# Two attention passes over graph edges: fewer semaphore waits in VectorE's loop body, another order of TensorE's sums, four PSUM banks for them

## The diff under test

The wait on earlier sums in `select`, those on `tops_flipped` in `run_tops`, on `top_done` in `set_ends`, the two on `edge_done`, and those on `scale_set` and `weight_set` are left out of VectorE's code. `kept_max` becomes one run of 2 x 8 + 1 places, so that its first place is copied in every second slot. The copy of `known` moves from the head of the slot behind `part[0]`, and `set_ends` moves behind `select`. TensorE runs `sum_step(0)` to `sum_step(3)` ahead of `flip_tops`, where two stood behind it. The turned ends move into bank 0, beside the turned scores, and bank 1 becomes a fourth bank of sums.

```diff
--- before.py
+++ after.py
@@ -885,7 +885,7 @@
         run_top = take(heads * P)[0:GS]
         run_ends = take(G4).rearrange("p (h j) -> p h j", h=heads)
         run_max = take(2 * heads * (GS + 1)).rearrange("p (r h j) -> p r h j", r=2, h=heads)
-        kept_max = take(2 * heads * (GS + 1)).rearrange("p (r h j) -> p r h j", r=2, h=heads)
+        kept_max = take(heads * (2 * GS + 1)).rearrange("p (h j) -> p h j", h=heads)
         known = take(6 * G4).bitcast(BF16).rearrange("p (r i j n) -> p r i j n", r=2, i=3, j=GS)
         scale = take(RING * G4).rearrange("p (r j h) -> p r j h", r=RING, j=GS)
         lifted, slope, drop_a, drop, term, term_s, gap, gap_c, weight = (edge[:, n] for n in range(9))
@@ -895,12 +895,12 @@
     idx_ring = core.idx_ring
 
     el_turned = core.bank(0, heads * P)[0:GS, :]
-    ends_turned = core.bank(1, G4).rearrange("p (h j) -> p h j", h=heads)
+    ends_turned = core.bank(0)[:, 2 * P:2 * P + G4].rearrange("p (h j) -> p h j", h=heads)
     top = core.bank(2, G4).rearrange("p (j h) -> p j h", j=GS)
     edge_parts = core.bank(4, GS * 6 * heads).rearrange("p (j i n) -> p j i n", j=GS, i=3)
     iota_ps = core.bank(3, P)
 
-    sum_banks = (5, 6, 7)
+    sum_banks = (1, 5, 6, 7)
 
     def sums(j):
         return core.bank(sum_banks[j % len(sum_banks)], heads * unit)
@@ -968,7 +968,6 @@
             def select(g, q, t):
 
 
-                ge(dve, sums_done[GS - 1], g - RING + 1)
                 nc.vector.tensor_tensor(
                     pick[:, q], iota_ps.unsqueeze(1).to_broadcast([P, GS, P]),
                     core.step_dst[:, cols(g, GS)].unsqueeze(2).to_broadcast([P, GS, P]), ALU.is_equal)\
@@ -978,14 +977,12 @@
 
                 dve.wait_ge(el_flipped, g + 1)
                 dve.wait_ge(reset_in[c % 2], (t * (RING // 2) + c // 2 + 1) * 16 * heads)
-                ge(dve, tops_flipped, g)
                 nc.vector.tensor_tensor_scan(run_top, reset_ring[:, c % 2], el_turned, 0.0, ALU.add, ALU.max)\
                     .then_inc(tops_run, 1)
 
             def set_ends(g):
 
                 dve.wait_ge(tops_flipped, g + 1)
-                ge(dve, top_done, g)
                 nc.vector.scalar_tensor_tensor(
                     run_ends, ends_turned, core.low[:, 1:2],
                     core.step_last[:, cols(g, GS)].unsqueeze(1).to_broadcast([P, heads, GS]), ALU.add, ALU.mult)\
@@ -1029,11 +1026,8 @@
                         select(s + 1, (c + 1) % RING, turn(t, c, -1, RING))
                     return
                 if mid:
-
-                    ge(dve, edge_done, s - 2)
-                    nc.vector.tensor_copy(known[:, r, :, :, 0:heads].rearrange("p i j h -> p i h j"),
-                                          core.er_parts[:, :, 0:heads, cols(gm, GS)])
-                    nc.vector.tensor_copy(kept_max[:, r, :, 0:1], kept_max[:, 1 - r, :, GS:GS + 1])
+                    if r == 0:
+                        nc.vector.tensor_copy(kept_max[:, :, 0:1], kept_max[:, :, 2 * GS:2 * GS + 1])
 
                     dve.wait_ge(top_done, s)
                     nc.vector.scalar_tensor_tensor(
@@ -1042,7 +1036,6 @@
                 if in_range(s, 0, NG):
 
                     dve.wait_ge(dl_in[c % 2], (t * (RING // 2) + c // 2 + 1) * 16)
-                    ge(dve, edge_done, s - 1)
                     nc.vector.tensor_scalar(pick_t[:, c % 2].rearrange("p j e -> p (j e)"), dl_ring[:, c % 2],
                                             core.part[:, 0:1], None, ALU.is_equal).then_inc(dl_free, 1)
                 if mid:
@@ -1065,21 +1058,23 @@
                 if mid:
                     dve.wait_ge(run_set, s * heads)
                     nc.vector.tensor_copy(part[0], now).then_inc(part_set, 1)
-                if in_range(s, 0, NG):
-                    set_ends(s)
                 if mid:
+                    nc.vector.tensor_copy(known[:, r, :, :, 0:heads].rearrange("p i j h -> p i h j"),
+                                          core.er_parts[:, :, 0:heads, cols(gm, GS)])
                     dve.wait_ge(part_set, s)
                     nc.vector.tensor_tensor(part[1], now, part[0], ALU.subtract).then_inc(max_set, 1)
                 if new:
                     select(s + 1, (c + 1) % RING, turn(t, c, -1, RING))
+                if in_range(s, 0, NG):
+                    set_ends(s)
                 if mid:
+                    kept = kept_max[:, :, r * GS + 1:(r + 1) * GS + 1]
                     dve.wait_ge(max_set, s)
-                    nc.vector.tensor_tensor(kept_max[:, r, :, 1:GS + 1], part[0], part[1], ALU.add)\
-                        .then_inc(kept_set, 1)
+                    nc.vector.tensor_tensor(kept, part[0], part[1], ALU.add).then_inc(kept_set, 1)
                 add(0)
                 if mid:
                     dve.wait_ge(kept_set, s)
-                    nc.vector.tensor_tensor(drop_a.rearrange("p j h -> p h j"), kept_max[:, r, :, 0:GS],
+                    nc.vector.tensor_tensor(drop_a.rearrange("p j h -> p h j"), kept_max[:, :, r * GS:(r + 1) * GS],
                                             reset.unsqueeze(1).to_broadcast([P, heads, GS]), ALU.add)\
                         .then_inc(drop_set, 1)
 
@@ -1090,10 +1085,8 @@
                 if mid:
 
                     dve.wait_ge(drop_set, s)
-
-                    ge(dve, scale_set, s - 1)
                     nc.vector.tensor_tensor(drop.rearrange("p j h -> p h j"), drop_a.rearrange("p j h -> p h j"),
-                                            kept_max[:, r, :, 1:GS + 1], ALU.subtract).then_inc(fall_set, 1)
+                                            kept, ALU.subtract).then_inc(fall_set, 1)
 
                     dve.wait_ge(edge_whole, s)
                     nc.vector.tensor_tensor(term, ring[:, (c - 1) % RING, :, el0:el0 + heads],
@@ -1111,9 +1104,6 @@
                 add(4)
                 if mid:
                     dve.wait_ge(edge_read, s)
-
-                    ge(dve, weight_set, s - 1)
-
                     nc.vector.tensor_scalar(gap_c, gap, 30.0, None, ALU.min).then_inc(gap_set, 1)
                 for j in range(5, GS):
                     add(j)
@@ -1178,11 +1168,11 @@
                     return
                 if in_range(s, 0, NG):
                     flip_el(s, c, t)
+                if old:
+                    for j in range(4):
+                        sum_step(j)
                 if in_range(s, 0, NG):
                     flip_tops(s)
-                if old:
-                    for j in range(2):
-                        sum_step(j)
                 if mid:
 
                     pe.wait_ge(max_set, s)
@@ -1194,7 +1184,7 @@
                                                 start=True, stop=True)
                     last.then_inc(edge_done, 1)
                 if old:
-                    for j in range(2, 6):
+                    for j in range(4, 6):
                         sum_step(j)
                 if in_range(s, 0, NG):
                     spread_ends(s, c)
```

## The computation

```python
def gat_layer(x, W, a_l, a_r, b, src, dst, num_nodes):
    heads, d = a_l.shape
    z = (x @ W).reshape(num_nodes, heads, d)
    el = jnp.einsum('nhd,hd->nh', z, a_l)
    er = jnp.einsum('nhd,hd->nh', z, a_r)
    e = el[src] + er[dst]
    e = jnp.where(e > 0, e, NEG_SLOPE * e)
    m = jax.ops.segment_max(e, dst, num_segments=num_nodes)
    ex = jnp.exp(e - m[dst])
    s = jax.ops.segment_sum(ex, dst, num_segments=num_nodes)
    alpha = ex / s[dst]
    msg = z[src] * alpha[:, :, None]
    out = jax.ops.segment_sum(msg, dst, num_segments=num_nodes)
    return out + b[None, :, :]
h = gat_layer(node_feats, W1, al1, ar1, b1, src, dst, N)   # 2 heads of 128
h = jax.nn.relu(h.reshape(N, HEADS * HID))
out = gat_layer(h, W2, al2, ar2, b2, src, dst, N)          # 1 head of 256
```

## Where the time went without the edit

| what | value |
|---|---|
| median of three runs | 5739.85 us |
| the profiled execution's own time | 5720.62 us |
| its span | 5718.8 us |
| PE busy | 3908.5 us (68%) |
| DVE busy | 3647.2 us (64%) |
| POOL busy | 3500.6 us (61%) |
| ACT busy | 1374.1 us (24%) |
| mean granted TensorE clock | 0.797 |

### Its profile

The page is one execution under the profiler, slowest core; times in us unless marked ns, Lnnn a source line. Parts: engine busy times, 40 slices in busy tenths (PEclk is TensorE's granted clock), DMA queues, the critical chain, the costliest instruction groups (busy, mean ns, idle before and its releaser), DMA issues. The chain is left out here.

```text
span 5718.8 us, 81597 instructions
## 1 busy us (share of the span) xinstructions
PE 3908.5 (68%) x16968; PEld 2903.7 (51%) x16968; DVE 3647.2 (64%) x11135; ACT 1374.1 (24%) x4355; POOL 3500.6 (61%) x3698
## 2 busy tenths in 40 slices
PE   1577776677767778777488766666667566666667
PEld 0355555555546666666344644444455444444445
DVE  5577777777757777777677665555554455555556
ACT  0144444444423333333222000000002100000004
POOL 1176666666347777777422277777773677777762
PEclk9877777777877777777688888878888777877779
DMA  1344444444234444444400633333332333333332
GB/s 47 106 125 116 119 116 115 119 115 114 82 108 131 131 129 127 129 128 129 127 10 13 169 105 105 105 105 105 105 105 74 110 105 105 105 105 105 105 91 93
DMA packets 292787, 605.59 MB, mean 106 GB/s; under 512 B 73991, under 2 KB 150549, under 8 KB 292582
## 3 DMA queue, kind: packets, MB, share of 16 engines
q0 software_dynamic: 169600, 466.20, 29.6%
q1 hardware_dynamic: 105846, 121.87, 7.1%
q10 hardware_dynamic: 17136, 15.63, 0.8%
HBM read 556.75 MB, written 46.67 MB: 106 GB/s over the span
## 5 line engine op out<-in xcount | busy, mean ns | idle before, releaser
L945 POOL DMA_INDIRECT work<-rows_gat,idx_ring x1760 | 1670.9, 949 | 980.5 <-issue 495.5
L1839 POOL DMA_INDIRECT work<-rows_gin,gin_idx x1764 | 1670.9, 947 | 787.9 <-issue 776.4
L1957 PE MATMUL psum<-work,hot 128*128 128x257 f32 (+1 forms) x3528 | 1262.8, 521 | 796.8 <-DMA work<-rows_gin,gin_idx 394.7
L1957 PEld LDWEIGHTS psum<-work,hot 128*128 128x128 f32 x3528 | 884.7, 266 | 1142.8 <-issue 562.4
L1898 DVE SCALAR_TENSOR_TENSOR arena<-arena,step_same,psum 128x257 f32 (+1 forms) x1764 | 849.8, 482 | 951.9 <-PE psum L1957 738.6
L1169 PE MATMUL psum<-arena,hot 128*128 128x258 f32 (+1 forms) x3520 | 1359.5, 532 | 16.4 <-DVE arena L1021 13.8
L1021 DVE SCALAR_TENSOR_TENSOR arena<-arena,psum 128x129 f32 (+1 forms) x2640 | 950.1, 391 | 451.1 <-PE psum L1169 388.5
L1169 PEld LDWEIGHTS psum<-arena,hot 128*128 128x128 f32 x3520 | 836.9, 261 | 242.0 <-DVE arena L1021 93.4
L1230 ACT ACTIVATE arena<-work,arena 128x129 f32<-128x129 f32 (+1 forms) x2640 | 891.4, 424 | 11.1
L1155 PEld LDWEIGHTS psum<-arena,hot 128*128 128x128 f32 x3520 | 445.8, 198 | 17.8 <-issue 1.0
L1146 PE MATMUL psum<-ident,arena 8*128 8x8 f32 x330 | 55.8, 216 | 570.4 <-DVE arena L982 570.4
(11 more groups left out here) (305 smaller groups left out, 3768.6 us busy)
## 6 DMA issues: line engine op xcount, KB each, us to landing
arena<-dl_rows SPq DMA_DIRECT2D x220, 256.0 KB
work<-rows_gin,gin_idx POOLq DMA_INDIRECT x1764, 2.8
work<-rows_gat,idx_ring POOLq DMA_INDIRECT x1760
rows_gat<-work SPq DMA_DIRECT2D x49, 130.0 KB, 1.9
rows_gat<-work SPq DMA_DIRECT2D x49, 129.0 KB, 2.2
rows_gin<-arena ACTq DMA_DIRECT2D x49, 128.5 KB, 3.6
x_rows<-arena ACTq DMA_DIRECT2D x49, 128.0 KB, 2.4
work<-x_rows SPq DMA_DIRECT2D x49, 128.0 KB, 3.7
```

The source lines that it names most:

```text
L945: nc.gpsimd.indirect_dma_start(ring[:, c, j], None, table, bass.IndirectOffsetOnAxis(ap=idx_ring[:, c, j:j + 1], axis=0)).then_inc(rows_in ...
L1839: nc.gpsimd.indirect_dma_start(ring[:, c, j], None, table, bass.IndirectOffsetOnAxis(ap=idx_ring[:, c, j:j + 1], axis=0)).then_inc(rows_in ...
L1957: nc.tensor.matmul(sums(j), pick[:, c % 2, j], ring[:, c, j], start=True, stop=True)\
```

## A guess before measuring

With TensorE's idle time filled, GpSimd was taken to set the pace, 9.9 and 9.8 us a slot. First pass 155 us less plus second pass about 25 us less made 180 us: 5560 us, between 5520 and 5675 us.

## Timing with the edit

Change in run time: +0.67%.

The changed kernel takes 5770.64 us (median of 8 runs, 5758.62 to 5791.55), the kernel before 5736.78 us (median of 8 runs). The ratio is 1.0067, with a 95% interval of 1.0047 to 1.0088: slower by 0.7%, where 5560 us was predicted. The profiled execution took 5768.47 us.

The account below looks back on a forecast made before the run.

Parts of the forecast that it names:

- The new order fills TensorE's idle time with four sums: TensorE's wait for VectorE's scan, 3.3 us a first-pass slot, would be filled with four sums; the order alone gives some 80 us.
- The pace that GpSimd sets: GpSimd's busy time plus own issue gaps: a floor of 9.9 us a slot in the first pass, 9.8 in the second.
- the 25 us of the second pass: Second pass: slots go from about 10.2 to 10.0 us, 110 x 0.2, about 25 us less.
- The body then fits: First-pass loop: without seven waits a slot the body is held and VectorE's 4.4 us a turn go; up to 120 us, 0.65.
- the case that the body is still fetched every turn: First-pass loop still fetched each turn: the order alone gives some 80 us, kernel about 5660 us.
- The strongest way to a slower kernel: VectorE's later set_ends delays the first addition and TensorE's fifth sum, 0.3 us in 220 slots; with fetches staying, about 5805 us.
- The chances: Whole kernel: faster by over 0.5% 0.93, within 0.5% 0.04, slower by over 0.5% 0.03.

## Review

### Why the prediction was wrong

The prediction was 5560 us, 180 us less than before; the changed kernel took 5770.64 us, 0.67% more. Point by point:

- **"The new order fills TensorE's idle time with four sums": this is the step that failed.** Four sums ahead of the turning back of the maxima did fill the old rest (TensorE's wait for VectorE's scan went from 291.3 to 39.0 us in 1000 us). But part of the rest was moved rather than filled: TensorE, now early, reaches the fifth sum 1.4 us before VectorE has made the first addition (117.8 us in 82 slots). And the sum had no term for TensorE's clock; it took the matmuls to last as long as before. **The main cause of the loss is TensorE's granted clock in the first pass: 0.78 before, 0.68 after**, so 64% of the time at 1.2 GHz for 44%. The same 128x2 matmuls took 314 ns each for 247 ns, and TensorE's busy time went from 8.2 to 10.0 us a slot. What shows it is a kernel with more work: with two useless products of 128x128 by 128x224 put into the 1.4 us wait of each slot and nothing else changed, the clock rose to 0.81, TensorE's busy time without them fell to 8.3 us a slot, and the kernel took 5632.41 us, 2.3 points or 130 us less than the changed one. With TensorE's order alone put back, VectorE's order and the four banks left as changed, it took 5672.95 us at a clock of 0.77. So the loss of 88 us comes only with TensorE's new order, and with the rest filled the same order took 40 us less than the old one. It takes VectorE's new order too: with TensorE's order as changed and `select` moved behind the sixth addition, the wait was 0.8 us a slot, the clock 0.76 and the time 5635.22 us.

- **How a rest and the clock go together.** In a slot of the changed kernel TensorE rests at 809 to 811 us with the clock high, and pays at 814 to 820 us, when it is fully busy. The fall hits whatever stands there: the four early sums, packed behind sums 6 and 7 without a break. The Trainium skill, "TensorE: Matmul & The Clock Gate", § A second HAM failure mode: psum-queue depth-cycling, states of another kernel that TensorE's short idle moments between groups of matmuls were frequent enough to make its clock go up and down between the two levels. By that section, the traces agree: the means of 0.78 and 0.68 are mixtures of the two. Why the new place of the rest keeps the clock low for longer (7.7 us of a slot for 5.1 us, on average) is not shown by any run here, and the amount of rest does not explain it: TensorE rested for 288 us of 1000 before the change at 0.78, for 174 us after it at 0.68, for 129 us with the wait filled at 0.81, and for 114 us with only the loop body moved, at 0.69. That filling this rest raised the clock is shown; by what rule is open.

- **A lower clock does not always cost.** With the waits alone left out the clock was 0.81, with TensorE's order put back 0.77, and the times are alike (5670.73 and 5672.95 us). In the second pass the change lowered it from 0.76 to 0.73, and the pace stayed.

- **The pace that GpSimd sets: right as a bound, reached by another kernel.** The prediction took GpSimd's busy time and its own gaps for a floor of 9.9 us a slot in the first pass and 9.8 in the second, and expected slots of 10.1 and 10.0 us. The changed kernel took 12.1 us in the first pass and 10.2 in the second, so the 25 us of the second pass did not come either. With both the useless products and the loop body moved by 60 instructions, the slots took 10.0 us in both passes and the kernel 5543.57 us, 16 us from the prediction. The floor itself was read a little high: in that kernel GpSimd's own time was 9.6 and 9.7 us a slot.

- **"The body then fits" and its standstills go: half right, for the wrong reason.** Before the change VectorE stood still twice in each turn of four slots, at the head of the loop body (62.9 us in 1000 us of the first pass) and before its scan (33.7 us), and the prediction expected 6.5 in 10 that both go, 4.4 us a turn, as seven waits fewer in each slot would shorten the body enough to be held. The second went, and with the waits and one small copy left out alone the kernel before became 0.9% faster (5670.73 us). The first stayed (60.1 us), with 105 instruction packets in 1000 us for 108. For the case that the body is still fetched every turn the prediction gave the order of work alone some 80 us, without a working, and 5660 us; it was fetched, and that order lost 88 us in place of them. The body has 309 instructions before and 289 after, and length was not what kept the 289 from being held: with 60 single instructions ahead of the loop the same body was fetched no more, the standstill at the head of a turn went from 60.1 to 4.4 us, and the kernel took 5656.25 us, 2.0 points below the changed one. The Trainium skill, "Runtime: NRT & Kernel Launch", § Instruction fetch mechanics, states that most engines hold two blocks of 256 instructions, filled in order, and that a taken branch to a target outside them has to fetch it first. By that rule a body of 289 can be held only if it touches no third block, and the run with the moved body agrees in that its place decided. At which place of a block either loop begins, and what ended the standstill before the scan, no run shows.

- **The strongest way to a slower kernel** was named as a longer chain (`set_ends` behind `select`, the fifth sum waiting for the first addition) with the fetches staying, 5805 us. Both conditions came true, and the wait was the right one. But its 1.4 us were not the price: with them filled by useless products the fifth sum came no earlier after the matmuls ahead of it, and the loss was gone. VectorE's new order alone cost nothing (5672.95 us with it and the four banks, 5670.73 us without them).

- **The chances.** Faster was given 0.93 on a sum of two gains, one of which rested on a guess about length and the other on TensorE's durations staying what they were. The trace of the kernel before has a granted clock of 0.78 in the very stretch, and it went unused. As it was, the waits' removal won 0.9 points, TensorE's order lost 1.5, and the sum is 0.7% slower.

### What to carry to other kernels

Where the mean granted clock of a stretch is between 0.5 and 1, TensorE's durations are no constants: a reordering that fills one of its rests and opens another can change them (here 247 to 314 ns for one matmul), so compare clock and mean matmul time before counting a gain, and try a useless matmul in the rest that is left. Measure the parts of a bundled change alone; here one part won 0.9% and another lost 1.5%. When a loop stands still at its head once a turn with instruction packets beside it, try to move the loop by some instructions as well as to shorten it: here 20 instructions fewer left the fetches as they were, and a move by 60 ended them.

### What the runs showed of the hardware

- A kernel can get faster by useless work: with two added products of 128x128 by 128x224 a slot, 105 us of TensorE in 1000 us of the first pass, it took 130 us less, and the granted clock was 0.81 for 0.68 there and 0.85 for 0.73 in the second pass.
- A rest of 1.6 us that ended at 811.3 us was followed by half clock under full load from 814 to 820 us. With the loop body moved, no rest in 1000 us was longer than 1.6 us and the mean clock was still 0.69.
- 60 instructions ahead of a loop of 289 took away all of its repeated fetches, 105 packets in 1000 us, and 2.9 us in each turn of four slots. Over the first pass that is 77 us; 113 us were measured, and what the rest of the gain is was not tried.
